# Pairwise bilinear products: each load of x as two DMAs, 120 rows and 8 rows

**Profiler page.** One profiled execution on the slowest core, in us unless ns is written; L12 is line 12 of the kernel. 1 busy time (PEld: TensorE's weight loads), 2 busy tenths in 40 slices (PEclk: granted clock), 3 DMA queues, 4 the chain that ended last, 5 costly groups with the idle time before them and its releaser, 6 DMA issues.

```text
span 778.5 us, 11271 instructions
## 1 busy us (share of the span) xinstructions
PE 730.3 (94%) x3648; PEld 450.9 (58%) x3648; DVE 666.5 (86%) x960; ACT 52.4 (7%) x65; POOL 0.7 (0%) x6
## 2 busy tenths in 40 slices
PE   6999999999999999999999999999999999999991
PEld 4666666666565555565555655555555556556560
DVE  3999999998989888889889898888988988988991
ACT  1000000000000000000000000000000000000000
POOL 0000000000000000000000000000000000000000
PEclk9999999999999999999999999999999999999996
DMA  9999999999999999999999999999999999999995
GB/s 365 411 425 427 427 426 422 421 424 426 420 418 418 419 430 418 421 422 420 420 426 419 417 415 408 416 417 405 403 406 406 423 405 404 403 412 419 411 406 213
DMA packets 37883, 319.46 MB, mean 410 GB/s; under 512 B 4208, under 2 KB 4208, under 8 KB 13168
## 3 DMA queue, kind: packets, MB, share of 16 engines
q1 hardware_dynamic: 33696, 296.50, 91.7%
q10 hardware_dynamic: 4176, 22.81, 7.2%
HBM read 29.88 MB, written 289.41 MB: 410 GB/s over the span
## 4 chain that ended last, share of the span: by engine, by line
DMA 58%; PE 23%; DVE 12%; issue 5%; DVEq 0%; SPq 0%; ACT 0%
DMA out_dram<-out_sb 57%; PE slot L243 21%; DVE out_sb L313 12%; PE slot L227 2%; DMA x_sb<-x_dram 1%; DVEq L309 0%; SPq L182 0%; ACT xt_sb L196 0%; DVEq L107 0%
## 5 line engine op out<-in xcount | busy, mean ns | idle before, releaser
L313 DVE TENSOR_TENSOR out_sb<-slot,x_sb 128x640 f32<-128x640 f32 (+8 forms) x960 | 666.5, 763 | 96.3 <-PE slot L243 65.7
L243 PE MATMUL slot<-w_sb,xt_sb 64*128 64x320 f32 (+7 forms) x3264 | 681.9, 484 | 25.9 <-DVE out_sb L313 21.2
L243 PEld LDWEIGHTS slot<-w_sb,xt_sb 64*128 64x128 f32 x3264 | 409.6, 186 | 267.4 <-DVE out_sb L313 190.9
L196 ACT COPY xt_sb<-slot 128x768 f32<-128x768 f32 x64 | 51.2, 799 | 684.9 <-PE slot L227 656.8
L227 PEld LDWEIGHTS slot<-identity,x_sb 128*128 128x128 f32 x384 | 41.3, 142 | 44.0 <-DVE out_sb L313 23.3
L227 PE MATMUL slot<-identity,x_sb 128*128 128x128 f32 x384 | 56.6, 284 | 6.2 <-DMA x_sb<-x_dram 6.2
L196 ACT ACT_TABLE_LOAD x1 | 1.3, 1283 | 1.2 <-PEq L332 1.2
L218 POOL TENSOR_SCALAR_AFFINE_SELECT identity<-identity 128x128 f32<-128x128 f32 x1 | 0.3, 294 | 0.2 <-POOL identity L216 0.2
L216 POOL MEMSET identity<- 128x128 f32 x1 | 0.2, 206 | 0.3 <-POOLq L332 0.3
L332 POOL MEMSET const-bfloat16-1.0<- 128x1 bf16 x1 | 0.1, 102 | 0.0
L332 POOL MEMSET const-uint8-127<- 128x1 uint8 x1 | 0.1, 102 | 0.0
## 6 DMA issues: line engine op xcount, KB each, us to landing
out_dram<-out_sb SPq DMA_DIRECT2D x64, 1440.0 KB, 19.1
out_dram<-out_sb SPq DMA_DIRECT2D x32, 1472.0 KB, 20.1
out_dram<-out_sb SPq DMA_DIRECT2D x32, 1312.0 KB, 19.3
out_dram<-out_sb SPq DMA_DIRECT2D x32, 1184.0 KB, 20.2
out_dram<-out_sb SPq DMA_DIRECT2D x32, 1056.0 KB, 21.0
out_dram<-out_sb SPq DMA_DIRECT2D x32, 928.0 KB, 20.6
x_sb<-x_dram ACTq DMA_DIRECT2D x29, 768.0 KB, 10.6
x_sb<-x_dram SPq DMA_DIRECT2D x2, 768.0 KB, 15.4
```

The source lines that it names most:

```text
L196: nc.scalar.copy(xt_sb[s % 2][:, k0:k1].rearrange("p k b -> p (k b)"), slots[slot][:, 0:(k1 - k0) * P]).then_inc(xt_ready, 1)
L243: return nc.tensor.matmul(slots[slot][:, at * E:(at + jn) * E], xt_sb[s % 2][rows, i // 2, :], w_sb[rows, col * E:(col + jn) * E], start=T ...
L313: nc.vector.tensor_tensor(out_sb[:, o:o + jn * E], slots[slot][:, at:at + jn * E], x_tile[:, xj:xj + jn * E], ALU.mult).then_inc(scaled, 1)
```

**Timings so far.**

| what | value |
|---|---|
| median of three runs | 776.88 us (776.79 to 778.16) |
| the profiled execution: own time, span | 781.54 us, 778.5 us |
| TensorE matmul busy | 730.3 us (94%) |
| VectorE busy | 666.5 us (86%) |
| ScalarE busy | 52.4 us (7%) |
| DMA: bytes moved, mean rate | 319.46 MB, 410 GB/s |
| queue q1 (SyncE): packets, MB, share of 16 engines | 33696, 296.50, 91.7% |
| queue q10 (ScalarE, 29 loads of x): packets, MB, share | 4176, 22.81, 7.2% |
| store of 1440 KB: median from issue to landing | 19.1 us |
| load of x, 768 KB, on ScalarE's queue: issue to landing | 10.6 us |
| chain that ended last, by engine | DMA 58%, TensorE 23%, VectorE 12%, issue 5% |

**Reference program.**

```python
i_idx, j_idx = _pair_idx(24)          # all pairs i < j, 276 of them
xi = x[:, i_idx, :]                   # x: (4096, 24, 64)
xj = x[:, j_idx, :]
y = jnp.einsum('bpe,pef->bpf', xi, W) * xj    # W: (276, 64, 64)
```

**Change tried.** Loads of x from tile 1 on, on both queues, are issued as two DMAs, one of rows 0 to 119 and one of rows 120 to 127. Both count up the same semaphore by 16, and the waits ask for 32 for each load. The load of tile 0, the weights and the stores stay as they are.

```diff
+    X_ROWS = [(0, 120), (120, P)]
...
             def load_x(tile):
-                sp.dma_start(x_sb[tile][:], x_tiles[tile]).then_inc(x_loaded[tile], 16)
+                for r0, r1 in X_ROWS:
+                    sp.dma_start(x_sb[tile][r0:r1], x_tiles[tile, r0:r1]).then_inc(x_loaded[tile], 16)
...
             def load_x(c, s):
-                act.dma_start(x_sb[s % X_BUFFERS][:], x_tiles[number(c, s)]).then_inc(x_loaded[s % X_BUFFERS], 16)
+                for r0, r1 in X_ROWS:
+                    act.dma_start(x_sb[s % X_BUFFERS][r0:r1], x_tiles[number(c, s), r0:r1]).then_inc(
+                        x_loaded[s % X_BUFFERS], 16)
...
-                                pe.wait_ge(x_loaded[(s + 1) % X_BUFFERS], 16 * loads(c, s + 1))
+                                pe.wait_ge(x_loaded[(s + 1) % X_BUFFERS], 16 * len(X_ROWS) * loads(c, s + 1))
...
-                                dve.wait_ge(x_loaded[s % X_BUFFERS], 16 * loads(c, s))
+                                dve.wait_ge(x_loaded[s % X_BUFFERS], 16 * len(X_ROWS) * loads(c, s))
```

**Outcome.** Change in run time: +1.7%.

The kernel became slower: 790.21 us (789.88 to 791.36) against 776.84 us, a ratio of 1.0169 (95% interval 1.0154 to 1.0184), 13.4 us more. The profiled execution took 790.12 us, its span is 788.0 us. The profiled execution of before (781.54 us) lies 4.7 us above its median, so the two spans differ by less than the medians do.

A forecast was written before the change was run, and what follows sets the result against it. Limits: TensorE early (22.6 us a tile), then store landings paced by one slow DMA engine (23.8). Relieving it gives 23.2: 0.6 us times some 29 tiles, 17 us less; forecast 760 us, range 750 to 782.

The forecast's parts named there:

- what bounds the kernel: Whole kernel: TensorE limits early tiles at 22.6 us; later a store's landing, VectorE and the next store, at 23.8 us.
- how the rows are dealt: Split x loads: 120 rows go to fifteen engines, eight each; the last eight rows to eight engines, one each.
- the relieved engine is the slow one: Store-limited tiles: the engine losing 49 of 614 KB is the slow one; 23.2 us a tile, 17 us less.
- the rival: Store-limited tiles: slow engine gets a ninth row, or all are alike; 0.24 us times 29 tiles, near 784 us; slower 0.19.
- apart from their rows the split loads cost nothing: ScalarE's queue: extra issues and semaphore counts lie far ahead of need and cost nothing.

**Why the prediction was wrong.**

The prediction was 760 us, in a range up to 782, and faster with a chance of 0.72. The kernel took 790.21 us.

**Where the time went.** Two losses add up to the 13.4 us. First, the pace: the whole kernel waits, store after store, for one DMA engine that is 2 to 4% slower than the others in most of its packets (439 to 448 ns for 11520 bytes in place of 432), and the change gave that engine a ninth row of x for each tile. With the split in the loads from tile 4 on alone, the kernel took 784.17 us, 7.1 more than before, at 24.04 us a tile in place of 23.79. Second, the start: with the split in the loads of tiles 1 to 3 alone it took 783.46 us, 6.4 more, with the old pace but the first store landing at 32.4 us in place of 26.5. The sum is 13.5 us, with some 2 us of uncertainty in each part.

**Right: what bounds the kernel.** I read the chain as limited by TensorE early (22.6 us a tile) and by the landing of stores later (23.8 us). (I put the change after the first few tiles; in the kernel before, stores head the chain from 166.5 us on, after about seven.) I read the fact that 422 GB/s were moved between 300 and 400 us while the stores completed at 413 as a backlog that most engines work off faster than one. The semaphore writes show exactly that: in a store of tile 28 one engine lands 4.6 us after the second last and 13.1 us after the first in the kernel before, and 6.6 and 13.5 us in the one after.

**Right: how the rows are dealt.** I took 120 rows to go to fifteen engines and eight to eight. The count of small packets on ScalarE's queue rose by 203, 7 for each of 29 loads, which is 15 + 8 in place of 16. The Trainium skill ("DMA: Bandwidth & Descriptors", the section on why a DMA increments its semaphore by 16) has the largest number up to 16 that divides the rows; the counts agree with it for 120, 8, 4, 7, 2, 64 and 112 rows.

**Wrong: the relieved engine is the slow one.** This step carried the forecast, 17 us less. The rows I had could tell that one engine was slow, not which one. Of sixteen engines one loses its rows, eight get a ninth and seven keep theirs, and yet I gave 0.72 to faster, which needs the one. The trace of the changed kernel shows nine rows of x on the engine that lands last, so it is one of the eight and not the relieved one. Two runs, with the loads from tile 4 on cut in other ways, place it more closely. Cut into 120, 4 and 4 rows, which gives four engines ten rows and eleven engines eight, the kernel took 778.19 us, within the measurement of before, and the slow engine had eight rows. Cut into 112, 7, 7 and 2 rows, which gives two engines ten rows, five nine and nine engines seven, it took 784.98 us at 24.06 us a tile, and the slow engine had nine rows in three shares. So the slow engine takes part in DMAs of eight and of seven rows and in none of four or two: one of the fifth to the seventh, if small DMAs always use the same first engines. Both runs were on one chip, and whether it is the same engine on another isn't shown. Nor did any run take rows off the slow engine, so the gain that I forecast for that case is untested.

**Right in mechanism, as the rival: a ninth row costs 0.24 us a tile.** I gave this as the way to the other side, 784 us. With the loads from tile 4 on alone split it was 784.17 us. What was off was the chance, 0.19 for all that ends slower.

**Wrong: apart from their rows the split loads cost nothing.** I took the extra issues and semaphore counts to lie on ScalarE's queue, far ahead of need, and gave them no term. I looked at the loads in the steady part, where each is issued three tiles ahead of its use, and not at the three that run beside the weights at the start. There, packets of 6144 bytes took 413 ns in the median in place of 234. The mean went up less, from 270 to 401 ns, and the mean is what adds up: a load gives each engine eight of them, so three loads are 24 packets and 24 x 0.13 us is 3.1 us on each engine. Packets of weights beside them were slow as well (5888 bytes: 304 ns in the median in place of 225); all loads and weights of the start together took 25.0 us an engine in place of 20.2. So 4.8 us are seen in the packets. The start in all cost 6.4 us, a term that the sum didn't have, and it put the time above even the rival's. It isn't the number of DMAs: two DMAs a load, cut by columns, took 779.05 us with the old start, and two cut by rows into 64 + 64, 785.87 us with the slow one. In the steady part, where a load's packets alternate with those of stores, the median was 234 ns in both kernels.

Why does a cut by rows double the packets' time when loads run alone? By the Trainium skill ("DMA: Bandwidth & Descriptors", on the descriptor swizzle) the sixteen engines of a DMA of 128 partitions write one port of SBUF each. It also says ("SBUF — State Buffer", on the DMA port swizzle) that partitions 0 to 63 reach only eight of sixteen ports. Two engines on one port would give twice 234 ns, 468 as an estimate from this case's own packets; 435 ns were measured with 64 + 64, and 121 ns for half rows that stay on their engines. The runs agree with it. They don't prove it: with other rows an engine also reads from other places of x in memory, and no run here changed one side alone. That stays open.

**Why the start wasn't made up.** An engine's packets for one tile, at their usual durations, add up to about 23.0 us (eight each of 432 twice, 441, 394, 356, 319 and 281 ns for the seven stores, eight of 234 for x, 3 ns less for each overlap, and eight small ones). That is already above TensorE's 22.6 us, and the slow engine needs 23.8. So the DMA queues don't run dry, and time that they lose at the start is gone: with the first loads alone split, the first store of all landed 6 us later than before (32.4 against 26.5), and the first store of tile 12, counted from 0, still 5.8 us later (317.9 against 312.1).

**What to carry to other kernels.**

When a kernel waits for whole DMAs and its queues don't run dry, as here, its pace is that of the slowest DMA engine, and a change that deals bytes unequally helps only if one knows which engine that is. A DMA's count of semaphore writes tells how many engines share it, and the spread of those writes whether one of them is behind. Here a load cut by columns cost 2.2 us and one cut by rows 9.0, so try columns first if a load must be cut, and look at the start of the kernel by itself, where loads run beside loads. And if the trace shows that one of sixteen is slow but not which, the chance that the change hits it is to be counted, not assumed.

**What the hardware showed that I had not expected.**

One DMA engine was 2 to 4% slower than the others in most of its packets (439 to 448 ns for 11520 bytes in place of 432, in the trace after); in the store looked at in tile 28 one engine landed last in every kernel of this study, up to 13.5 us after the first. Why that engine is slower no run here shows. A DMA share of 1.00 to 1.01 in the profile didn't show it, as the other engines had a backlog for most of the run. And loads that are cut by rows ran at nearly twice the time a packet (413 to 435 ns in place of 234) where they ran beside other loads, but at 234 ns where they alternated with stores.
